# A ring of four PSUM banks, and attended sums spread over three engines

## What was changed

Projections and scores take turns in one ring of four banks. In each superblock from the first to the fourteenth, two quads (the second one of its second and of its third unit, `OTHER`) are no longer summed by VectorE: ScalarE copies their spread weights to SBUF, GpSimd multiplies them with `kept`, and ScalarE adds up each pair's product in an activation with `accum_out`. In the unit that has a score, VectorE's loop leaves out the fourth attended sum and takes it up in the next unit, ahead of that unit's first masked quad; the attended sum skips quads in `OTHER`. The candidate product and the warm-up matmuls use `key_ps`. Cut: the declarations of the new tiles and semaphores, the renamed banks of the last stages, and the waits of the last stage.

```diff
-HIST_BANKS = 3
+RING_BANKS = 4
+def ring_order():
+    for unit in range(UNITS):
+        yield "quad", 2 * unit
+        yield "quad", 2 * unit + 1
+        if unit in SCORED_IN:
+            yield "score", SCORED_IN[unit]
+    yield "score", LAST - 1
+    yield "score", LAST
+RING = tuple(ring_order())
+RING_AT = {taker: at for at, taker in enumerate(RING)}
+OTHER = tuple(2 * (start + k) + at for start in range(0, 56, SB_UNITS) for k, at in ((1, 1), (2, 1)))
+COPIES_HELD = 2
+SUM_LAG = 2
...
# GpSimd
+            def multiply(n):
+                g = OTHER[n]
+                pool.wait_ge(spread_copied, n + 1)
+                pool.wait_ge(masked_summed, 2 * g + 2)
+                wait(pool, product_summed, 2 * (n - COPIES_HELD + 1))
+                pool.tensor_tensor(product_sb[:, n % COPIES_HELD, :, :].rearrange("p v s -> p (v s)"),
+                                   spread_copy[:, n % COPIES_HELD, :],
+                                   kept[:, g % KEPT_SLOTS, :, :].rearrange("p v s -> p (v s)"),
+                                   ALU.mult).then_inc(product_made, 1)
...
+                for n, g in enumerate(OTHER):
+                    if SB_START[j] <= g // 2 < SB_START[j + 1]:
+                        multiply(n)
...
# ScalarE
+            def copy_spread(n):
+                act.wait_ge(attn_spread, OTHER[n] // 2 + 1)
+                wait(act, product_made, n - COPIES_HELD + 1)
+                act.activation(spread_copy[:, n % COPIES_HELD, :], attn_ps[:, OTHER[n] % 2, 0:QCOLS],
+                               ACT.Copy).then_inc(spread_copied, 1)
+            def product_sum(n):
+                act.wait_ge(product_made, n + 1)
+                wait(act, product_summed, 2 * n)
+                for v in range(2):
+                    col = 2 * OTHER[n] + v
+                    act.activation(act_scratch[:, v, :], product_sb[:, n % COPIES_HELD, v, :], ACT.Copy,
+                                   accum_out=attended[:, col:col + 1]).then_inc(product_summed, 1)
...
                 relu(unit)
+                for n, g in enumerate(OTHER):
+                    if g // 2 == unit + KEY_LAG - DELAY:
+                        copy_spread(n)
+                    if g // 2 == unit + KEY_LAG - DELAY - SUM_LAG:
+                        product_sum(n)
...
# TensorE
+            def wait_bank(kind, n):
+                at = RING_AT[kind, n] - RING_BANKS
+                if at >= 0:
+                    before, m = RING[at]
+                    if before == "quad":
+                        pe.wait_ge(masked_summed, 2 * (m + 1))
+                    else:
+                        pe.wait_ge(max_ready, m + 1)
...
-                    wait(pe, masked_summed, 2 * (g - HIST_BANKS + 1))
+                    wait_bank("quad", g)
                     half_project(g, 0)
...
-                wait(pe, max_ready, j)
+                wait_bank("score", j)
...
-                    wait(pe, attn_summed, UNIT_PAIRS * (unit - 1 if unit > FREE_AT else unit))
+                    freed = 2 * (unit - 1 if unit > FREE_AT else unit)
+                    wait(pe, attn_summed, summed_before(freed))
+                    wait(pe, spread_copied, others_before(freed))
...
+                    if unit == KEY_LAG:
+                        pe.wait_ge(cand_ready, 1)
...
# VectorE
-                wait(dve, attn_summed, 2 * (g - KEPT_SLOTS + 1))
+                freed = g - KEPT_SLOTS
+                if freed in OTHER:
+                    dve.wait_ge(product_made, others_before(freed) + 1)
+                elif freed >= 0:
+                    dve.wait_ge(attn_summed, summed_before(freed) + 2)
...
+                    if q in OTHER:
+                        continue
...
+                if unit - 1 in SCORED_IN and unit > DELAY:
+                    attended_sum(unit - DELAY - 1, (3,))
                 masked_sum(2 * unit)
                 if unit >= DELAY:
-                    attended_sum(unit - DELAY)
+                    attended_sum(unit - DELAY, (0, 1, 2) if unit in SCORED_IN else range(UNIT_PAIRS))
```

More of the change, by code:

```diff
@@ L112, in build @@
         parts = sb("parts", [128, 2, SEQ], BF16)
+        spread_copy = sb("spread_copy", [128, COPIES_HELD, QCOLS])
+        product_sb = sb("product_sb", [128, COPIES_HELD, 2, SEQ])
+        act_scratch = sb("act_scratch", [128, 2, SEQ])
         hist_sum = sb("hist_sum", [128, HALF])
@@ L126, in build, with ring_bank @@
         result = sb("result", [1, 2, HALF])
-        hist_ps = psum("hist_ps", [128, HIST_BANKS, 512])
+        ring_ps = psum("ring_ps", [128, RING_BANKS, 512])
         key_ps = psum("key_ps", [128, 2, 512])
-        score_ps = psum("score_ps", [128, 512])
         attn_ps = psum("attn_ps", [128, 2, 512])
         w1 = param("w1").rearrange("p (c n) -> p c n", c=3)
-        z1 = hist_ps[:, 0:2, 0:HALF]
+        def ring_bank(kind, n):
+            return ring_ps[:, RING_AT[kind, n] % RING_BANKS, :]
+        z1_banks = RING_AT["quad", QUADS - 2] % RING_BANKS
+        z1 = ring_ps[:, z1_banks:z1_banks + 2, 0:HALF]
         z2, z3, z4 = (bank.rearrange("p (h n) -> p h n", h=2)
-                      for bank in (hist_ps[0:HID2, 2, :], hist_ps[0:HID3, 2, :], score_ps[0:1, :]))
+                      for bank in (ring_bank("score", LAST - 1)[0:HID2], ring_bank("score", LAST - 1)[0:HID3],
+                                   ring_bank("score", LAST)[0:1]))
         def superblock(unit):
@@ L140, in superblock, with others_before, summed_before @@
             return j, unit - SB_START[j]
+        def others_before(g):
+            return sum(other < g for other in OTHER)
+        def summed_before(g):
+            return 2 * (g - others_before(g))
         def attn_banks(unit):
@@ L146, in key_banks @@
         def key_banks(unit):
-            return hist_ps[:, 0:2, :] if unit == UNITS - 1 else key_ps
+            return ring_ps[:, z1_banks:z1_banks + 2, :] if unit == UNITS - 1 else key_ps
         warmup_cleared = sem("warmup_cleared")
@@ L182, in build @@
         attn_spread = sem("attn_spread")
+        spread_copied = sem("spread_copied")
+        product_made = sem("product_made")
+        product_summed = sem("product_summed")
         attn_summed = sem("attn_summed")
@@ L361, in _ @@
             act.wait_ge(cand_product, 1)
-            act.activation(cand[:, :], score_ps[:, 0:HALF], ACT.Identity, bias=param("bi")).then_inc(cand_ready, 1)
+            act.activation(cand[:, :], key_ps[:, 0, 0:HALF], ACT.Identity, bias=param("bi")).then_inc(cand_ready, 1)
             act.wait_ge(query_ready, 1)
@@ L384, in keep_busy @@
             def keep_busy():
-                pe.matmul(score_ps[:, 0:QCOLS], warmup[:, 0:128], warmup[:, :], start=True, stop=True)
+                pe.matmul(key_ps[:, 1, 0:QCOLS], warmup[:, 0:128], warmup[:, :], start=True, stop=True)
             def queries():
@@ L400, in queries @@
                 for h in range(2):
-                    product = pe.matmul(score_ps[64 * h:64 * h + 64, 0:HALF], param("wi"),
+                    product = pe.matmul(key_ps[64 * h:64 * h + 64, 0, 0:HALF], param("wi"),
                                         candT[:, h, :, :].rearrange("f g v -> f (g v)"), start=True, stop=True)
@@ L407, in whole_project @@
                 for h in range(2):
-                    product = pe.matmul(hist_ps[64 * h:64 * h + 64, g, 0:QCOLS], param("wi"),
+                    product = pe.matmul(ring_bank("quad", g)[64 * h:64 * h + 64, 0:QCOLS], param("wi"),
                                         history[:, 0, h, 2 * g:2 * g + 2, :].rearrange("f p s -> f (p s)"),
@@ L416, in half_project @@
                 for h in range(2):
-                    product = pe.matmul(hist_ps[64 * h:64 * h + 64, g % HIST_BANKS, 0:QCOLS], param("wi", rows),
+                    product = pe.matmul(ring_bank("quad", g)[64 * h:64 * h + 64, 0:QCOLS], param("wi", rows),
                                         history[rows, unit % LOAD_SLOTS, h, 2 * at:2 * at + 2, :].rearrange("f p s -> f (p s)"),
@@ L451, in score @@
                 pe.wait_ge(relu_done, UNIT_PAIRS * end)
-                wait(pe, max_ready, j)
+                wait_bank("score", j)
+                bank = ring_bank("score", j)
                 for k in range(end - start):
@@ L456, in score @@
                         quad = (2 * (start + k) + c // 2) % HID_SLOTS
-                        product = pe.matmul(score_ps[32 * c:32 * c + 32, 0:SEQ], wv_rows[:, c % 2, k, :],
+                        product = pe.matmul(bank[32 * c:32 * c + 32, 0:SEQ], wv_rows[:, c % 2, k, :],
                                             hidden[:, quad, c % 2, :], start=(k == 0), stop=(start + k == end - 1))
@@ L495, in mlp_stage @@
                 if stage == 1:
-                    pe.wait_ge(attn_summed, pairs.stop)
+                    pe.wait_ge(attn_summed, summed_before(pairs.stop // 2))
+                    pe.wait_ge(product_summed, 2 * others_before(pairs.stop // 2))
                     for h in range(2):
@@ L502, in mlp_stage @@
```

(10 more changed lines are left out.)

## What the kernel has to compute

```python
B, S, F, E, A = (1024, 200, 128, 64, 64)
...
cand = candidate_features @ Wi + bi
hist = history_features @ Wi + bi
qh = cand @ Wq
kh = hist @ Wk
hidden = jax.nn.relu(qh[:, None, :] + kh)
scores = hidden @ Wv
mask = seq[None, :] < history_length[:, None]
scores = jnp.where(mask, scores, -1000000000.0)
attn = jax.nn.softmax(scores, axis=1)
interest = jnp.einsum('bs,bse->be', attn, hist)
avg = jnp.sum(hist * mask[:, :, None], axis=1) / lens
x = jnp.concatenate([interest, cand, avg], axis=1)
x = jax.nn.relu(_bn(x @ W1 + b1, g1, be1, m1, v1))
x = jax.nn.relu(_bn(x @ W2 + b2, g2, be2, m2, v2))
x = jax.nn.relu(_bn(x @ W3 + b3, g3, be3, m3, v3))
return jax.nn.sigmoid(x @ Wo + bo)[:, 0]
```

## Baseline

| | |
|---|---|
| median of three runs | 213.23 us (212.33 to 213.26) |
| the profiled execution | 213.45 us, its span 211.4 us |
| PE busy | 198.2 us (94%) |
| DVE busy | 176.3 us (83%) |
| ACT busy | 105.7 us (50%) |
| POOL busy | 68.7 us (33%) |
| chain that ended last | PE 81%, DVE 7%, DMA 4% |

### One profiled run, no edit

The page is one execution under the profiler, slowest core; times in us unless marked ns, Lnnn a source line. Parts: engine busy times, 40 slices in busy tenths (PEclk is TensorE's granted clock), DMA queues, the critical chain, the costliest instruction groups (busy, mean ns, idle before and its releaser), DMA issues.

```text
span 211.4 us, 7330 instructions
## 1 busy us (share of the span) xinstructions
PE 198.2 (94%) x2628; PEld 93.1 (44%) x2628; DVE 176.3 (83%) x1083; ACT 105.7 (50%) x304; POOL 68.7 (33%) x124
## 2 busy tenths in 40 slices
PE   7798999999999999999999999999999999897764
PEld 3333444445454545454544545454545444452431
DVE  1457569898989999898989898999989898989950
ACT  2125555455555454555545555545455554455633
POOL 7900050462315060605042231506060504215800
PEclk9999999999999999999999999999999999999995
DMA  6999999797969789798979797988879793000000
GB/s 187 401 425 414 415 358 335 278 310 239 325 235 332 283 295 326 235 305 271 317 258 309 256 329 245 300 303 311 313 271 299 246 315 126 0 3 0 5 0 0
DMA packets 10229, 53.78 MB, mean 254 GB/s; under 512 B 1105, under 2 KB 2001, under 8 KB 10194
## 3 DMA queue, kind: packets, MB, share of 16 engines
q1 hardware_dynamic: 9906, 52.95, 71.4%
q10 hardware_dynamic: 288, 0.37, 0.6%
HBM read 53.32 MB, written 0.00 MB: 252 GB/s over the span
## 4 chain that ended last, share of the span: by engine, by line
PE 81%; DVE 7%; DMA 4%; issue 2%; ACT 2%; POOL 1%; SPq 1%; DVEq 0%; ACTq 0%; POOLq 0%
PE hist_ps L417 42%; PE key_ps L445 20%; PE score_ps L457 11%; PE attn_ps L475 6%; DMA history<-history_dram 4%; DVE scratch L592 3%; DVE kept L579 3%; PE score_ps L512 1%; DVE inv_len L637 1%; PE hist_ps L488 1%; PE hist_ps L504 1%; ACT hidden L323 1%; ACT x L339 1%; PE hist_ps L499 0%; ACT result L351 0%
## 5 line engine op out<-in xcount | busy, mean ns | idle before, releaser
L323 ACT ACTIVATE hidden<-key_ps,query 128x200 f32<-128x200 f32 x252 | 87.0, 428 | 64.2 <-PE key_ps L445 64.2
L417 PE MATMUL hist_ps<-history,params 64*64 64x400 f32 x1008 | 113.5, 506 | 3.3 <-DVE kept L579 1.9
L579 DVE SCALAR_TENSOR_TENSOR kept<-item,lens,hist_ps 128x200 f32<-128x200 f32 x256 | 95.0, 418 | 21.5 <-PE hist_ps L417 19.3
L592 DVE CUSTOM_DVE_ANT_0 scratch<-attn_ps,kept 128x200 f32<-128x200 f32 x240 | 73.1, 360 | 1.6 <-PE attn_ps L475 1.6
L417 PEld LDWEIGHTS hist_ps<-history,params 64*64 64x64 f32 x1008 | 39.1, 132 | 37.3 <-issue 34.9
L445 PE MATMUL key_ps<-kept,params 64*64 64x400 f32 x504 | 55.4, 502 | 0.0
L268 POOL TENSOR_SCALAR attn<-weights,inv_sum 128x200 f32<-128x200 f32 x17 | 7.3, 432 | 124.6 <-DVE inv_sum L607 124.6
L445 PEld LDWEIGHTS key_ps<-kept,params 64*64 64x64 f32 x504 | 18.2, 132 | 27.9 <-DVE kept L579 22.0
L457 PE MATMUL score_ps<-hidden,wv_rows 128*32 128x200 f32 x512 | 25.3, 336 | 1.5 <-ACT hidden L323 1.5
L475 PEld LDWEIGHTS attn_ps<-parts,spread 64*64 64x64 bf16 x480 | 13.9, 106 | 27.4 <-POOL parts L281 10.4
L475 PE MATMUL attn_ps<-parts,spread 64*64 64x200 bf16 x480 | 22.2, 249 | 0.8 <-POOL parts L281 0.7
(11 more groups left out here) (69 smaller groups left out, 59.9 us busy)
## 6 DMA issues: line engine op xcount, KB each, us to landing
history<-history_dram SPq DMA_DIRECT2D x63, 800.0 KB, 5.3
history<-history_dram SPq DMA_DIRECT2D x2, 400.0 KB, 5.2
candT<-candidates_dram SPq DMA_DIRECT2D x1, 256.0 KB, 6.2
params<-parameters_dram SPq DMA_DIRECT2D x1, 248.5 KB, 12.4
params<-parameters_dram ACTq DMA_DIRECT2D x1, 226.5 KB, 2.7
lens_raw<-lengths_dram ACTq DMA_DIRECT2D x1, 136.5 KB, 4.0
probability<-result SPq DMA_DIRECT2D x1, 2.0 KB
```

The lines of the kernel that those rows point to most:

```text
L323: act.activation(hidden[:, g % HID_SLOTS, v, :], banks[:, v, at * SEQ:(at + 1) * SEQ], ACT.Relu, bias=query[:, 2 * g + v:2 * g + v + 1]).t ...
L417: product = pe.matmul(hist_ps[64 * h:64 * h + 64, g % HIST_BANKS, 0:QCOLS], param("wi", rows), history[rows, unit % LOAD_SLOTS, h, 2 * at: ...
L579: dve.scalar_tensor_tensor(out=kept[:, g % KEPT_SLOTS, u, :], in0=item[:, :], scalar=pair_len[:, col:col + 1], in1=hist_ps[:, g % HIST_BAN ...
L592: dve.tensor_tensor_reduce(scratch[:, at, v, :], banks[:, at, v * SEQ:(v + 1) * SEQ], kept[:, q % KEPT_SLOTS, v, :], 1.0, 0.0, ALU.mult, A ...
```

## Measured

The kernel now needs 1.2% less time.

The changed kernel takes 210.21 us (median of 4, 209.74 to 210.29) beside 212.78 us for the kernel before on the same chip: a ratio of 0.9877, 95% interval 0.984 to 0.9913. The profiled executions have spans of 208.3 and 211.4 us.

The account below looks back on a forecast made before the run. The prediction took the loop through the single pair of key banks as the remaining bound: 11.12 us per block against 11.46, 4.7 us over about 14 blocks, less 0.5 us for ScalarE, leaving 4.2 us: 209.0 us, range 206.5 to 212.6.

Parts of the forecast that it names:

- VectorE stops being the limit: Loop over units: with at most 1.44 us of attended sums moved per block, VectorE keeps about 10 us and no longer limits.
- the 0.49 us of the one row that was read: Block of four units before the change: VectorE idles little, 0.49 us before one masked sum, out of 11.46 us.
- a moved sum frees 0.36 us of VectorE: VectorE's attended sums: moving four of sixteen per block takes away at most 4 x 0.36 = 1.44 us.
- the fourth bank lets projections run one quad further ahead: Projections on TensorE: a fourth ring bank lets them run one quad further ahead; no separate time given.
- the loop of keys and relus then sets three units at 2.48 us: Single pair of key banks: relus take 1.38 us and wait 1.10 us for the next keys, 2.48 us per unit.
- the unit with the score takes 3.68 us: One unit per block, with the score product: read from the earlier profile as 3.68 us.
- 11.12: Block after the change: three units of the key loop and one score unit make 11.12 us.
- 0.34: Gain per block in the loop over units: 0.34 us under the 11.46 us of before.
- two summing activations, at 1.12 us, just overfill ScalarE's gap of 1.10 us: ScalarE between relus: two activations of about 0.56 us each overfill the gap; 0.04 us per block charged, 0.5 us in all.
- The copy, put at 0.6 us: ScalarE's copy for a moved quad: an estimate of 0.6 us, said to fit the gap between relus.
- 4.7 less 0.5: Whole loop: 4.7 us gained over about 14 blocks, less 0.5 us for ScalarE's overfill, leaving 4.2 us.
- The sum kept back: Attended sum left out in the score unit: it falls on a moved quad, so it emits nothing but a wait.

## Review

### Why the prediction was right in its range and wrong in its reason

The main cause of the 2.57 us (212.78 to 210.21) is the fourth bank that projections can take, gained by sharing the bank of the scores. With the ring of four banks alone, and every attended sum back on VectorE, the kernel took 210.0 us beside 213.14 (ratio 0.986, interval 0.981 to 0.991). With the sums moved and three banks for projections it took 213.69 beside 213.14 (1.003, 0.9997 to 1.0063).

A quad is four users, a unit two quads, and a block four units with one score product. The keys of a unit and ScalarE's relus on them wait for each other; VectorE's masked sum frees a projection's bank.

How it works, read from the rows: VectorE needs 2.52 us in a unit with all its sums, TensorE and ScalarE need 2.49 us for a unit's keys and relus. Before, a projection needed the bank of three quads back, which VectorE freed only behind a unit's four attended sums. In two units of each block TensorE waited at that bank (units of 2.60 and 2.52 us, together 0.14 us too long). A fourth bank lets VectorE carry its backlog into the unit with the score, where TensorE spends 1.5 us on work that gives VectorE no quads. The same slack covers a 1.67 us reciprocal early on: the ring alone brings that stretch from 14.70 to 14.09 us, the moved sums alone leave it at 14.71.

Point by point:

- That VectorE stops being the limit because four of its sixteen attended sums per block leave it: this step failed. The total of VectorE's work was not what held TensorE; where it stood was. With three banks and the sums moved, VectorE was busy 118.0 us between 30 and 170 us instead of 129.6, and the block stayed at 11.46 us. It was not full before either: 129.6 of 140 us leaves about 0.85 us idle per block, more than the 0.49 us of the one row that was read. The sums were taken from the two units in which VectorE waited for TensorE afterwards, and the two late units kept theirs. With the two quads taken from the late units instead, and three banks, the block did fall, to 11.34 us, from 11.45; the whole did not follow clearly (212.7 us beside 213.01, ratio 0.9985, interval 0.9959 to 1.001), since a later stretch grew by 0.67 us.
- That a moved sum frees 0.36 us of VectorE, given as the most: VectorE is busy 14.2 us less for 56 sums, about 0.25 us each, because a sum's record runs on while the next has begun (they start every 0.29 us).
- That the fourth bank lets projections run one quad further ahead: it was named and given no time. It is what the gain came from.
- That the loop of keys and relus then sets three units at 2.48 us: right. After the change they last 2.49 us. With that loop opened, so that the keys of one bank wait for two relus instead of four, two of them fell to 2.37 us (207.26 us in all). In the kernel before, the same opening left the block at 11.45 us.
- That the unit with the score takes 3.68 us: mis-sized. The row it was read from lies before any weights were spread; with the spreading's 0.17 us on TensorE the unit takes 3.85 us. So the block's floor was 3 x 2.49 + 3.85 = 11.32 us, not 11.12, and the gain per block 0.12 us, not 0.34.
- That two summing activations, at 1.12 us, just overfill ScalarE's gap of 1.10 us: they do not. A summing activation starts 0.35 us after the one before it (107.72 to 108.07), so two take about 0.7 us and not 1.12; the records of an activation and its read overlap. ScalarE kept 0.41 us to spare. The copy, put at 0.6 us without a row for it, measured 0.52 us.
- The 4.2 us forecast against 2.57 us measured comes out of this: the blocks gave 1.60 us, where 4.7 less 0.5 had been priced, and 0.54 us in unit 3 and 0.70 us near the end had not been priced at all. Two errors ran against each other and brought the time nearer to the forecast. That the range of 206.5 to 212.6 us held it says little for the reasoning: it is 6.1 us wide, and the 1.60 us of the blocks by themselves would have fallen into it too.
- Of the 0.70 us near the end, the ring alone gave 0.31 us (12.26 to 11.95) and the moved sums alone 0.01 us. The other 0.39 us came only with both, and the thirteen blocks were then 0.29 us longer than with the ring alone; why was not settled.
- The sum kept back falls on a quad that is moved and changes nothing; this was said, and no run tried it by itself.

The profile also misled: it puts the wait of the keys' weight loads down to VectorE's masked sums (24.1 us between 30 and 180 us in the changed kernel). By the program, the keys loaded at 107.96 us need a masked sum that was read out by 106.59 us, and the load starts 0.12 us after the relus that began at 106.46 have ended (107.84). The Trainium skill, "Perfetto Trace Analysis", section "DVE / Act Engine Instruction", says that a record ends when the write is acknowledged and that the semaphore becomes visible only after that; the 0.11 to 0.12 us that these traces show between a record's end and what it releases agree with it.

### What to carry to other kernels

When two engines of nearly equal pace hand buffers to each other, count the buffers before moving work: a spare bank lets the slower one's backlog ride over to the stage where it can catch up, and that can be worth more than a lighter engine. If work is moved, take it from the unit in which the other engine waits, not from the average; here that shortened the block from 11.45 to 11.34 us, though the whole kernel not beyond its scatter. Take the floor of a loop from a unit that has all of the steady state's work in it.

### What the runs showed of the hardware that was not expected

TensorE's granted clock falls in the last layers, at a moment that differs between executions, and this moves the span. Between 202 and 206 us it was 0.56 in the changed kernel and 0.77 in the ring alone (1.0 is 2.4 GHz, 0.5 is 1.2 GHz); before it TensorE had waited 1.42 us for VectorE in both, and between 198 and 202 us it was 1.00 in both. From the timeline of the changed kernel, then of the ring alone:

```profile
203.23 1.70 PE L593 MATMUL ring_ps<-x,params 32*1 32x464 f32 x2
```

```profile
203.07 0.94 PE L593 MATMUL ring_ps<-x,params 32*1 32x464 f32 x2
```

In the other five profiles this product took 1.70 us too. So the two spans, 208.3 and 207.3 us, do not say that the moved sums cost a microsecond; the starts of the last score products are 192.86 and 192.82 us. Executions of one kernel differ like this too: of nineteen of the kernel before, the two at a mean clock of 0.993 had spans of 209.9 us, and the three at 0.983 or 0.984 had 211.5 to 212.5 us.

A rare step of 0.1 to 0.2 us shows in blocks of kernels with moved sums (11.52 us once in thirteen in the changed kernel, 91.81 to 103.33), and in none of the thirteen with the ring alone. Its cause is open.
